# Split products for every unit of the last three dense blocks, and three slots for the attention output

## The edit

Dense blocks 5, 6 and 7 have no whole unit any more: all four of their units are split. The ring of the attention output has three slots instead of four; the tile for whole parts holds one unit for each slot instead of two, the tiles for high and low parts four instead of three.

```diff
-ATT_SLOTS = 4
-WHOLE_MOST, WHOLE_LEAST = 2, 1
+ATT_SLOTS = 3
+WHOLE_MOST, WHOLE_LEAST, LAST_DENSE = 2, 1, 3
...
     def whole_units(b):
         kind, i = BLOCKS[b]
         if kind == "ctx":
             return 0
+        if kind == "dense" and i >= NQ - LAST_DENSE:
+            return 0
         return WHOLE_MOST if kind in "kv" and i == 0 else WHOLE_LEAST
...
-        aT_full = sb("aT_full", [P, ATT_SLOTS, WHOLE_MOST, P])
-        aT_hi = sb("aT_hi", [P, ATT_SLOTS, TB - WHOLE_LEAST, P], F32R)
-        aT_lo = sb("aT_lo", [P, ATT_SLOTS, TB - WHOLE_LEAST, P], F32R)
+        aT_full = sb("aT_full", [P, ATT_SLOTS, WHOLE_LEAST, P])
+        aT_hi = sb("aT_hi", [P, ATT_SLOTS, TB, P], F32R)
+        aT_lo = sb("aT_lo", [P, ATT_SLOTS, TB, P], F32R)
...
                     w = whole_units(BLOCKS.index(("dense", i)))
-                    nc.vector.tensor_copy(aT_full[:, a, 0:w].rearrange("p h t -> p (h t)"), aT_out[:, 0:w * P])
+                    if w:
+                        nc.vector.tensor_copy(aT_full[:, a, 0:w].rearrange("p h t -> p (h t)"), aT_out[:, 0:w * P])
```

## What the kernel has to compute

```python
x = x + softmax(layernorm(x) @ ctx.T) @ ctx
h = layernorm(x) @ w_qkv.T                 # w_qkv: 6144 x 512
a = causal_attention(h)                    # 128 x 4096
x = x + a @ w_dense.T                      # w_dense: 512 x 4096
y = layernorm(x)
x = x + (silu(y @ W_gate.T) * (y @ W_up.T)) @ W_down.T
```

## Where the time went without the edit

| | |
|---|---|
| median of 3 runs | 158.74 us (157.96 to 159.66) |
| the profiled execution | 158.4 us, of which the span is 156.6 us |
| TensorE matmul busy | 150.6 us (96%) |
| VectorE busy | 100.9 us (64%) |
| ScalarE busy | 96.0 us (61%) |
| GpSimd busy | 75.6 us (48%) |
| granted TensorE clock | 1.0 |

### One profiled run, no edit

The page is one execution under the profiler, slowest core; times in us unless marked ns, Lnnn a source line. Parts: engine busy times, 40 slices in busy tenths (PEclk is TensorE's granted clock), DMA queues, the critical chain, the costliest instruction groups (busy, mean ns, idle before and its releaser), DMA issues.

```text
span 156.6 us, 2504 instructions
## 1 busy us (share of the span) xinstructions
PE 150.6 (96%) x817; PEld 111.4 (71%) x819; DVE 100.9 (64%) x247; ACT 96.0 (61%) x220; POOL 75.6 (48%) x70
## 2 busy tenths in 40 slices
PE   6999999999999999999999999999999988999993
PEld 2889887446656768778787877778697764455992
DVE  0658779998779195697788877878843136114332
ACT  3345559926028795996959779494976010997320
POOL 2100000599608779597796969789597001000000
PEclk9999999999999999999999999999999999999999
DMA  5999999999999999999999999999999995000002
GB/s 132 346 387 345 221 224 221 223 224 222 223 223 220 220 222 223 219 221 225 224 222 226 226 225 229 223 228 208 268 211 273 222 290 119 4 0 0 0 2 67
DMA packets 66445, 31.36 MB, mean 200 GB/s; under 512 B 23040, under 2 KB 64256, under 8 KB 66432
## 3 DMA queue, kind: packets, MB, share of 16 engines
q1 hardware_dynamic: 66288, 30.94, 98.7%
q10 hardware_dynamic: 144, 0.26, 0.4%
HBM read 25.43 MB, written 0.26 MB: 164 GB/s over the span
## 4 chain that ended last, share of the span: by engine, by line
PE 82%; issue 7%; ACT 3%; DMA 2%; DVE 2%; POOL 2%; POOLq 0%; ACTq 0%
PE bank L470 10%; PE bank L485 9%; PE bank L487 8%; PE bank L486 8%; PE bank L626 8%; PE bank L422 8%; PE bank L516 7%; PE bank L568 5%; PE bank L585 4%; PE bank L378 3%; DMA raw<-in_ctx 2%; PE bank L524 2%; PE bank L649 2%; PE bank L647 2%; POOL wt_lo L353 2%
## 5 line engine op out<-in xcount | busy, mean ns | idle before, releaser
L353 POOL TENSOR_TENSOR wt_lo<-turned_split,wt_hi 128x512 fp32r<-128x512 f32 x58 | 72.8, 1286 | 39.6 <-ACT wt_hi L680 39.4
L680 ACT ACTIVATE wt_hi<-turned_split 128x512 fp32r<-128x512 f32 x58 | 34.7, 622 | 3.7 <-PE bank L481 2.8
L809 DVE STREAM_TRANSPOSE turned_split<-raw 128x512 f32<-128x512 f32 x50 | 32.7, 683 | 0.0
L485 PE MATMUL bank<-wt_hi,xT_hi 128*128 128x512 f32 x44 | 22.6, 514 | 0.0
L750 ACT ACTIVATE p_sb<-p_sb,s_negmax 128x128 f32<-128x128 f32 x32 | 12.5, 391 | 9.2 <-DVE s_negmax L917 9.2
L487 PE MATMUL bank<-wt_hi,xT_lo 128*128 128x512 f32 x44 | 17.3, 394 | 0.0
L486 PE MATMUL bank<-wt_lo,xT_hi 128*128 128x512 f32 x44 | 17.2, 392 | 0.0
L672 ACT ACTIVATE wt_hi<-bank 128x512 fp32r<-128x512 f32 x16 | 9.1, 599 | 10.7 <-PE bank L378 6.9
L809 DVE STREAM_TRANSPOSE turned_whole<-raw 128x512 f32<-128x512 f32 x18 | 12.3, 688 | 4.0 <-DMA raw<-in_L_attn_w_dense 3.9
L470 PE MATMUL bank<-turned_whole,xT_full 128*128 128x512 f32 x28 | 14.1, 595 | 0.1
L816 DVE TENSOR_TENSOR wt_lo<-bank,wt_hi 128x512 fp32r<-128x512 f32 x16 | 10.6, 686 | 4.1 <-ACT wt_hi L672 4.0
(11 more groups left out here) (131 smaller groups left out, 293.3 us busy)
## 6 DMA issues: line engine op xcount, KB each, us to landing
raw<-in_L_attn_w_qkv SPq DMA_DIRECT2D x36, 256.0 KB, 6.9
raw<-in_L_attn_w_dense SPq DMA_DIRECT2D x32, 256.0 KB, 6.8
raw<-in_ctx SPq DMA_DIRECT2D x3, 1024.0 KB, 9.5
ffn_wt<-in_L_attn_w_qkv SPq DMA_DIRECT2D x12, 256.0 KB, 7.0
raw<-in_ctx SPq DMA_DIRECT2D x4, 256.0 KB, 4.2
x_sb<-in_x ACTq DMA_DIRECT2D x1, 256.0 KB, 4.0
out<-raw SPq DMA_DIRECT2D x2, 128.0 KB, 1.8
ffn_wt<-in_L_ffn_W_gate SPq DMA_TRANSPOSE x1, 12.9
```

The lines of the kernel that those rows point to most:

```text
L353: nc.gpsimd.tensor_tensor(wt_lo[:, n_split[u] % WT_SLOTS, :], turned(u), wt_hi[:, n_split[u] % WT_SLOTS, :].bitcast(F32), ALU.subtract).th ...
L485: nc.tensor.matmul(dst[:], hi, w_hi, start=first, stop=False)
L680: nc.scalar.activation(wt_hi[:, n_split[u] % WT_SLOTS, :], turned(u), ACT.Copy).then_inc(turned_hi_ready, 1)
L809: nc.vector.transpose(turned(u).rearrange("p (j b) -> p j b", b=32), part).then_inc(unit_turned, 1)
```

## Measured

Slower: a run takes 1.0% more time than it did.

| | before | after |
|---|---|---|
| median of 10 runs | 158.40 us (157.89 to 159.66) | 160.12 us (159.68 to 161.32) |
| ratio after / before | | 1.0100, 95% interval 1.0066 to 1.0134 |
| TensorE matmul busy | 150.6 us | 151.3 us |
| ScalarE busy | 96.0 us | 98.0 us |
| GpSimd busy | 75.6 us | 79.3 us |

The account below looks back on a forecast made before the run. The prediction took TensorE to bound the dense blocks: 0.18 us saved per unit turned split, 0.54 us at most, the added work on other engines showing little or nothing. It expected 158.3 us, range 157.3 to 159.8.

Parts of the forecast that it names:

- little or nothing of it should show: Last head: its maxima slip by about 1 us, but TensorE asks for the results only near 120.4.
- the right danger: Order on VectorE and ScalarE: every unit of the last twelve takes a slot among six turned and ten split tiles.
- the delay of the last head: VectorE's last turns wait for GpSimd to near 116.5; the last head's maxima, begun at 116.30, slip about 1 us.
- both rings: Six turned and ten split tiles, in which every unit of the last twelve now takes a slot.
- The way to the other side: Slot waits delay last softmax and attention output past TensorE's slack in both last heads: 160.5 us; slower by over 1%, 0.12.
- TensorE's gain: Dense blocks: each plain unit turned split takes 0.18 us off TensorE, for three blocks 0.54 us at most.
- GpSimd's end: Three more subtractions of about 1.27 us move GpSimd's last end from 121.40 to near 125.2, before the last block.
- The three slots: Attention output's ring: three slots cost nothing, since block i-3 has been used before output i is copied.

## Review

### Why the prediction was wrong

The forecast was no change within 1%, 158.3 us with 157.3 to 159.8 as the range; the kernel took 160.12 us against 158.40 us, a ratio of 1.0100 (1.0066 to 1.0134).

**The main cause is ScalarE's order.** ScalarE does its instructions in program order, and in it two high copies, one that the change added and one that it made wait for a slot, stand ahead of two copies for which TensorE had hardly any time to spare. With nothing changed but the place of three high copies in ScalarE's program (these two and one more), the kernel took 158.10 us, a ratio of 0.9993 (0.9967 to 1.0020) to the kernel before, 158.22 us beside it: the whole loss was gone. The same moves were not tried on the kernel before; its trace leaves them little to gain there, at most about 0.25 us between 112.63, when by an estimate TensorE could have begun the q transposes, and 112.88, when it did.

- The high copy of block 7's second unit needs the slot that was used ten split units earlier. With a plain unit in each block that slot had long been free; with none it is held by the last unit of block 4. So ScalarE stood idle for 1.85 us, to 120.13, for that product, with the last exponentials behind it and block 6's attention output behind those: its copy began at 123.25, where TensorE had transposed it by about 121.8, and TensorE waited 0.9 us. With this one copy moved behind the exponentials the kernel took 158.93 us, a ratio of 1.0046 (1.0022 to 1.0071), and the wait was gone.
- The added high copy of block 6's first unit came ahead of the copy of the last q projection, and TensorE waited 1.1 us for that projection. With the high copies of block 6's first two units moved behind the q copy the kernel took 159.28 us, a ratio of 1.0074 (1.0048 to 1.0101), and the wait was 0.6 us.
- The rest of the wait for the q copy came through VectorE: its turns waited for GpSimd to free one of six turned tiles, so the maxima of group 6 and ScalarE's exponentials came later. With a seventh tile on top of both moves the wait was gone in the trace, at 157.68 us; with the seventh tile alone the kernel took 159.73 us (a ratio of 1.0124 to 158.09 us for the kernel before, no better than the changed kernel's 1.0100), so by the time this is the smaller part.

The Trainium skill, "Perfetto Trace Analysis", in the section on the Tensor Engine Instruction under "Per-engine timelines", says that ScalarE, VectorE and GpSimd are "strict FIFO" (first in, first out). The trace agrees: the exponentials began at 120.67 although their first maximum was there at about 118.8.

**What of the prediction failed.** The step was that "little or nothing of it should show", since TensorE asks for the last softmax near 120.4. It named the right danger, slots waited for in order, and sized the delay of the last head near 1 us. The last head's maxima did come 1.0 us later against block 4's start, but by another way than VectorE's slots: they waited for TensorE's scores, which the late q copy had delayed, so that the size fits is luck. And the last softmax still came in time, its exponentials ending at 122.22 and TensorE taking them at 122.37 without a wait. The step failed because the delay was held against that deadline alone. Behind the exponentials on ScalarE stood another piece of TensorE's input, block 6's attention output, asked for at 121.53 in the kernel before; and for the q copy there was no slack at all: TensorE came to it at 112.63 (the plain product's start at 111.77 plus about 0.86), the copy ended at 112.82, and the transposes began at 112.88. It also named both rings, but followed only VectorE's six turned tiles; that ScalarE's ten now reach back ten units, where for block 7's second unit they had reached back fourteen, was not worked out. The way to the other side that the prediction named (slots waited for delay the last softmax and the attention output in both of the last heads, 160.5 us, with 0.12 for slower by over 1%) is close in time and half right in the way: an attention output came late through a slot, the last softmax did not, and the q copy, the other half, is not in it.

**What held.** TensorE's gain was forecast at 0.54 us at most. With the three copies moved and the seventh tile, TensorE's time from block 4's plain product to the last dense product was 17.27 us, 0.58 us shorter than before the change; 0.12 us of that lies at the q copy, where the way from the plain product to the transposes took 0.99 us (111.56 to 112.55) against 1.11, so some 0.46 us is the gain of the products. The Trainium skill, "FP8 and Floating Point Precision", in "TensorE Precision Notes", gives true float32 four passes through the array. The trace agrees nearly: a plain unit costs 0.87 us, one float32r product of the same width 0.23 us, a ratio of 3.8. GpSimd's end held: 125.42 in a trace that runs 1.18 us late (forecast 125.2), four microseconds before the last block; its work cost time, as far as the traces show, only through the turned tiles that VectorE waited for. The wait ahead of the last block hardly changed (0.67 us before, 0.71 us after). The three slots cost nothing that shows: with four the ratio to the kernel before was 1.0143 (1.0075 to 1.0211) and both new waits stayed.

Not settled: how the difference between the two kernels divides exactly between the q copy and block 6's output. The wait for the q copy varied between profiled executions with the same order ahead of it (1.1 and 1.8 us), and with it VectorE's share: the exponentials of group 6 began 0.38 us later against block 4's plain product than before in the trace of the changed kernel, 0.80 to 1.04 us later in those with copies moved and six tiles. Only the sum, the whole loss, is firm.

### What to carry to other kernels

A ring of slots that some units skip reaches further back than its depth; take the skipping away, and the same depth lets the in-order engine that fills it run into its consumer. Before moving work to an engine that looks idle, list what stands behind the new instructions in that engine's program and when each piece is asked for, not only the piece that comes next. The cure can be an order: the same instructions with three copies placed later brought the ratio from 1.0100 to 0.9993.

### What was not expected of the hardware

Nothing in the engines' own speeds: a stream transpose took 0.68 and 0.69 us, a high copy 0.62 us and a subtraction on GpSimd 1.29 and 1.28 us before and after, and the granted clock stayed at 1.0. What surprised was how little slack a kernel has whose TensorE shows busy in 96% of the span: two delays of 1 us on an engine that is busy 61% of the time went into the time almost whole.
